# The scan's output written by VectorE straight into the tile that the output stage reads

### What does this kernel compute?

```python
def step(S, x):
    qt, kt, vt, bt, gt = x
    S = S * jnp.exp(gt)[..., None, None]
    kv = jnp.einsum('bhk,ebhkv->ebhv', kt, S)
    delta = (vt[None] - kv) * bt[..., None]
    S = S + kt[None, :, :, :, None] * delta[..., None, :]
    ot = jnp.einsum('bhk,ebhkv->ebhv', qt * scale, S)
    return (S, ot)
_, o = jax.lax.scan(step, S0, xs)
o = jnp.moveaxis(o, 0, 2)
core = jnp.einsum('ble,eblhv->blhv', w_full, o)
gate = _silu((h @ Wg).reshape(Bs, Ls, H, DV))
core = core * jax.lax.rsqrt(jnp.mean(core * core, axis=-1, keepdims=True) + 1e-05)
core = core * o_norm_weight * gate
return core.reshape(Bs, Ls, VDIM) @ Wo
```

### Which lines change?

VectorE writes `output` straight into `core_c`, a view of the same memory as `core` that holds 4 heads x 32 tokens on the partitions and the chunks along the row; `osb`, its stores and their semaphores go. The output stage reads that layout: the gate, which is computed by token tile, is stored to a new DRAM scratch by chunk (40 DMAs) and loaded back as one DMA over the place where the gate stood. ScalarE's copy after the transpose puts the columns back in token order. VectorE waits before chunk 1 until the second half of the inverses, which lies in the same memory, has been stored. The first `squares` moves ahead of the last two `output`s.

```diff
@@ -164,6 +164,7 @@
         GW_dram = nc.dram_tensor("GW_scratch", [4, NTOK, 24], F32, kind="Internal").ap()
         L_dram = nc.dram_tensor("L_scratch", [NC * SG * 4, C * C], F32, kind="Internal").ap()
         X_dram = nc.dram_tensor("X_scratch", [NC * SG * 4, C * C], F32, kind="Internal").ap()
+        G_dram = nc.dram_tensor("G_scratch", [128, NC, 128], F32, kind="Internal").ap()
         A_dram = nc.dram_tensor("A_scratch", [128, NC, SG * C], F32, kind="Internal").ap()
         P_dram = nc.dram_tensor("P_scratch", [NR, D], F32, kind="Internal").ap()
 
@@ -189,13 +190,14 @@
         kqs = [take(wreg, 1024 + 256 * q, 256).rearrange("p (h q n) -> p h q n", h=4, q=2) for q in range(2)]
         resid, ksd, ups = (take(wreg, 1536 + 512 * k, 512) for k in range(3))
         usb = [take(wreg, 3072 + 512 * q, 512) for q in range(2)]
-        osb = [take(wreg, 4096 + 128 * q, 128) for q in range(2)]
         sdec = take(wreg, 4352, 1024)
         qsum = [take(wreg, 5376 + 128 * q, 128) for q in range(2)]
         qtmp = take(wreg, 5632, 128)
         state4, sdec4 = (x.rearrange("p (s h e v) -> p s h e v", s=2, h=2, e=X) for x in (state, sdec))
 
         core = htf.rearrange("p (t n) -> p t n", t=TT)
+        core_c = htf.rearrange("p (c n) -> p c n", c=NC)
+        gate_c = hT[:, :, :].rearrange("p k n -> p (k n)").rearrange("p (t n) -> p t n", t=TT)
         sqb = wreg[:, 0:512]
         cstat = wreg[:, 512:592].rearrange("p (t h) -> p t h", t=TT)
         coreT = accf[:, 0:KC * NTOK].rearrange("p (k n) -> p k n", k=KC)
@@ -229,7 +231,7 @@
             "sm_mm", "lg_pre", "p_ok", "ab_pre", "ab_ok", "gw_ok", "gw_in", "vg_mm", "v_ok", "v_st0", "v_st1", "gt_ok", "gn_ok",
             "dec_mm", "dec_ok", "rg_ok", "dkq_ok", "kk_mm", "w_mm", "kk_rd", "at1_ok", "d_mm", "e_ok", "lt_ok", "at_ok", "lt_st0", "lt_st1", "at_st0", "at_st1",
             "l_in0", "l_in1", "x_ok", "x_st", "x_in0", "x_in1", "kv_in0", "kv_in1", "a_in0", "a_in1", "kqs", "q_sum", "wgam_ok", *(f"{x}{hh}" for x in ("ks_mm", "qs_ok", "r_ok", "u_mm", "u_ok", "up_ok", "su_mm", "sd_ok", "s_ok", "o_mm") for hh in range(2)),
-            "o_ok0", "o_ok1", "o_st0", "o_st1", "cn_a", "cn_b", "core_ok", "cT_mm", "cT_ok", "out_mm", "out_ok", "out_st0", "zeros", "dve2", "bn_std", "bn_pre")}
+            "o_ok0", "o_ok1", "g_st", "g_in", "cn_a", "cn_b", "core_ok", "cT_mm", "cT_ok", "out_mm", "out_ok", "out_st0", "zeros", "dve2", "bn_std", "bn_pre")}
         landed = [sem(f"landed{k}") for k in range(PGN)]
         block = ctx.enter_context(nc.Block())
 
@@ -277,10 +279,9 @@
             for name in ("wv", "wg", "wo"):
                 sp.dma_start(proj[name], io[name].rearrange("(k p) n -> p k n", p=128)).then_inc(S["wvg_in"], 16)
 
-            def by_chunk(dram, t, q, tile, n, done):
-
-                sp.dma_start(dram[:, 4 * t + q, :].rearrange("(h i) n -> i h n", h=4),
-                             tile[32 * q:32 * q + 32, :].rearrange("p (h n) -> p h n", h=4)).then_inc(done, 16)
+            def by_chunk(dram, t, q, tile, done):
+
+                sp.dma_start(dram[:, 4 * t + q, :].rearrange("(h i) n -> i h n", h=4), tile).then_inc(done, 16)
 
             for t in range(TT):
                 sp.wait_ge(S["kq_ok"], t + 1)
@@ -334,7 +335,13 @@
             for t in range(TT):
                 sp.wait_ge(S["v_ok"], t + 1)
                 for q in range(4):
-                    by_chunk(KV_dram[:, :, 128:256], t, q, dbuf[:, (t % 2) * D:(t % 2 + 1) * D], 128, S[f"v_st{t % 2}"])
+                    by_chunk(KV_dram[:, :, 128:256], t, q,
+                             dbuf[32 * q:32 * q + 32, (t % 2) * D:(t % 2 + 1) * D].rearrange("p (h n) -> p h n", h=4), S[f"v_st{t % 2}"])
+
+            for t in range(TT):
+                sp.wait_ge(S["gn_ok"], t + 1)
+                for q in range(4):
+                    by_chunk(G_dram, t, q, gate[32 * q:32 * q + 32, :, t * 128:(t + 1) * 128], S["g_st"])
 
             def inverses_out(hf):
                 sp.wait_ge(S["x_ok"], hf + 1)
@@ -371,32 +378,19 @@
                 load_attention(q, q)
 
             inverses_out(1)
-
-            last_tile = NC // 4 - 1
-
-            def store_output(j, r, c):
-
-                sp.wait_ge(S["o_ok0"], c + 1)
-                sp.wait_ge(S["o_ok1"], c + 1)
-                for h in range(4):
-                    sp.dma_start(core[32 * r:32 * r + 32, bass.ds(j, 1), 128 * h:128 * h + 128].rearrange("p t n -> p (t n)"),
-                                 osb[r % 2][32 * h:32 * h + 32, :]).then_inc(S[f"o_st{r % 2}"], 16)
-
-            def four_chunks(j, more):
-                for r in range(4):
-                    c, q, g = j * 4 + r, r // 2, j * 2 + r // 2
-                    if more and r % 2 == 1:
-                        sp.wait_ge(S["u_mm1"], c + 1)
-                        load_inverses(g + 2, q)
-                        sp.wait_ge(S["su_mm1"], c + 1)
-                        load_keys_values(g + 2, q)
-                        sp.wait_ge(S["o_mm1"], c + 1)
-                        load_attention(g + 2, q)
-                    store_output(j, r, c)
-
-            with sp.Fori(0, last_tile) as j:
-                four_chunks(j, True)
-            four_chunks(last_tile, False)
+            sp.wait_ge(S["g_st"], 16 * 4 * TT)
+            sp.wait_ge(S["vg_mm"], 2 * TT)
+            sp.dma_start(gate_c.rearrange("p t n -> p (t n)"), G_dram.rearrange("p c n -> p (c n)")).then_inc(S["g_in"], 16)
+
+            with sp.Fori(0, NC // 4 - 1) as j:
+                for q in range(2):
+                    c, g = j * 4 + (2 * q + 1), j * 2 + q
+                    sp.wait_ge(S["u_mm1"], c + 1)
+                    load_inverses(g + 2, q)
+                    sp.wait_ge(S["su_mm1"], c + 1)
+                    load_keys_values(g + 2, q)
+                    sp.wait_ge(S["o_mm1"], c + 1)
+                    load_attention(g + 2, q)
             for t in range(NT):
                 sp.wait_ge(S["out_ok"], t + 1)
                 sp.dma_start(io["out"][t * TP:min((t + 1) * TP, N), :], xt[0:min(TP, N - t * TP), t, :]).then_inc(S["out_st0"], 16)
@@ -699,8 +693,8 @@
 
             def core_back(t):
                 act.wait_ge(S["cT_mm"], t + 1)
-                nc.scalar.activation(coreT[:, :, t * 128:(t + 1) * 128], psum[:, t % 2, :].rearrange("p (k n) -> p k n", k=KC), ACT.Copy)\
-                    .then_inc(S["cT_ok"], 1)
+                nc.scalar.activation(coreT[:, :, t * 128:(t + 1) * 128].rearrange("p h (c i) -> p h c i", c=4),
+                                     psum[:, t % 2, :].rearrange("p (c h i) -> p h c i", c=4, h=4), ACT.Copy).then_inc(S["cT_ok"], 1)
 
             for t in range(TT):
                 act.wait_ge(S["cn_a"], t + 1)
@@ -1377,50 +1371,41 @@
                 nc.vector.tensor_tensor(state4[:, :, hh].rearrange("p s e v -> p s (e v)"), sdec4[:, :, hh].rearrange("p s e v -> p s (e v)"),
                                         psum[:, 4 * hh:4 * hh + 2, 256:512], ALU.add).then_inc(S[f"s_ok{hh}"], 1)
 
-            def output(c, q, hh, stored):
+            def output(c, q, hh):
 
                 v.wait_ge(S[f"o_mm{hh}"], c + 1)
                 v.wait_ge(S["q_sum"], c * 4 + (2 * hh + 2))
-                if stored is not None:
-                    v.wait_ge(S[f"o_st{q}"], stored)
-                nc.vector.tensor_tensor(osb[q][:, hh * 64:(hh + 1) * 64], psum[:, 4 * hh + 3, 0:64], qsum[q][:, hh * 64:(hh + 1) * 64], ALU.add)\
+                nc.vector.tensor_tensor(core_c[:, bass.ds(c, 1), hh * 64:(hh + 1) * 64].rearrange("p c n -> p (c n)"), psum[:, 4 * hh + 3, 0:64], qsum[q][:, hh * 64:(hh + 1) * 64], ALU.add)\
                     .then_inc(S[f"o_ok{hh}"], 1)
 
             def chunk(i, r, first):
                 c, q = i * 4 + r, (r - 1) % 2
-
-                stored = i * 128 + (-64, 0, 0, 64)[r]
-                if isinstance(i, int) and stored <= 0:
-                    stored = None
                 residual(c, r, i, 0)
                 if not first:
                     new_state(c - 1, 1)
-                    output(c - 1, q, 0, stored)
+                    output(c - 1, q, 0)
                 update(c, 0)
                 residual(c, r, i, 1)
                 new_state(c, 0)
                 if not first:
-                    output(c - 1, q, 1, None)
+                    output(c - 1, q, 1)
                 update(c, 1)
 
             for r in range(4):
+                if r == 1:
+                    v.wait_ge(S["x_st"], 32)
                 chunk(0, r, r == 0)
             with v.Fori(1, NC // 4) as i:
                 for r in range(4):
                     chunk(i, r, False)
-            output(NC - 1, 1, 0, 64 * (NC // 2 - 1))
-            output(NC - 1, 1, 1, None)
 
             st.n = base4 + 2 * NC
-            v.wait_ge(S["gn_ok"], TT)
+            v.wait_ge(S["g_in"], 16)
 
             def squares(t):
-                if t == 0:
-                    v.wait_ge(S["o_st0"], 64 * (NC // 2 - 2))
-                    v.wait_ge(S["o_st1"], 64 * (NC // 2 - 2))
```

(11 more changed lines are left out.)

### What does the profiler show before the change?

One profiled execution on the slowest core, in us unless ns is written; L12 is line 12 of the kernel. 1 busy time (PEld: TensorE's weight loads), 2 busy tenths in 40 slices (PEclk: granted clock), 3 DMA queues, 4 the chain that ended last, 5 costly groups with the idle time before them and its releaser, 6 DMA issues. The chain is left out here.

```text
span 1369.9 us, 26240 instructions
## 1 busy us (share of the span) xinstructions
PE 1173.0 (86%) x7702; PEld 540.5 (39%) x7702; DVE 864.6 (63%) x1580; ACT 499.6 (36%) x1131; POOL 528.2 (39%) x666
## 2 busy tenths in 40 slices
PE   6899999999999869999999997687990088888878
PEld 3333333333333224444444544354440055555544
DVE  4465666656666400554554575688999967777776
ACT  1154455555545401122222234555110045555531
POOL 1277777777777400000000000454221056666620
PEclk9999999999999879999999999777995589999999
DMA  5488888888888441200000314377214043444411
GB/s 186 152 255 257 260 271 255 255 263 270 256 258 276 140 184 57 67 0 0 1 0 4 119 40 66 86 171 172 62 39 130 0 128 70 94 83 82 83 39 67
DMA packets 214505, 178.07 MB, mean 130 GB/s; under 512 B 159935, under 2 KB 175551, under 8 KB 214434
## 3 DMA queue, kind: packets, MB, share of 16 engines
q1 hardware_dynamic: 187266, 90.38, 24.0%
q0 software_dynamic: 25920, 84.96, 20.1%
q10 hardware_dynamic: 1248, 1.91, 0.4%
HBM read 147.91 MB, written 26.64 MB: 127 GB/s over the span
## 5 line engine op out<-in xcount | busy, mean ns | idle before, releaser
L428 POOL DMA_INDIRECT arena<-P_scratch,arena x324 | 309.4, 955 | 112.1 <-issue 83.8
L754 PE MATMUL psum<-arena 128*128 128x512 f32 x648 | 309.1, 616 | 21.6 <-DVE arena L1115 15.1
L1115 DVE TENSOR_TENSOR arena<-psum,arena 128x512 f32<-128x512 f32 x324 | 215.3, 688 | 97.0 <-DMA arena<-P_scratch,arena 48.9
L527 ACT ACTIVATE arena<-arena 128x512 f32<-128x512 f32 x324 | 201.8, 630 | 201.7 <-DVE arena L1115 198.4
L754 PEld LDWEIGHTS psum<-arena 128*128 128x128 f32 x648 | 114.0, 191 | 219.2 <-DVE arena L1115 114.1
L434 POOL MEMSET accT<- 128x512 f32 x1 | 0.5, 525 | 296.5 <-DVE xt L1185 296.5
L937 PE MATMUL psum<-accT,arena 64*32 64x256 f32 x1280 | 55.9, 398 | 68.6 <-DVEq L1347 66.9
L823 PE MATMUL psum<-arena 128*128 128x512 f32 x240 | 108.0, 593 | 0.6 <-ACT arena L546 0.6
L828 PE MATMUL psum<-arena,hT 128*128 128x512 f32 x240 | 107.9, 592 | 0.0
L461 POOL TENSOR_TENSOR arena<-accT,arena 128x512 f32<-128x512 f32 x79 | 82.3, 1042 | 50.4 <-issue 50.4
L666 ACT ACTIVATE accT<-psum,arena 128x64 f32<-128x64 f32 x320 | 74.1, 314 | 54.7 <-PE psum L937 54.7
(11 more groups left out here) (208 smaller groups left out, 1680.5 us busy)
## 6 DMA issues: line engine op xcount, KB each, us to landing
arena<-ea_T SPq DMA_DIRECT2D x27, 768.0 KB, 6.1
arena<-P_scratch,arena POOLq DMA_INDIRECT x324, 3.9
L_scratch<-arena SPq DMA_DIRECT2D x40, 128.0 KB, 2.3
A_scratch<-arena SPq DMA_DIRECT2D x40, 128.0 KB, 1.7
arena<-KV_scratch SPq DMA_DIRECT2D x20, 256.0 KB, 3.1
accT<-X_scratch SPq DMA_DIRECT2D x80, 64.0 KB, 2.0
accT<-A_scratch SPq DMA_DIRECT2D x80, 64.0 KB, 2.6
arena<-wih_T SPq DMA_DIRECT2D x1, 3072.0 KB
```

Of the source, the lines that this page charges most:

```text
L428: nc.gpsimd.indirect_dma_start(pg[:, k % PGN, :], None, P_dram, bass.IndirectOffsetOnAxis(ap=srci[:, k:k + 1], axis=0)).then_inc(landed[k ...
L527: nc.scalar.activation(rl[:, k % RLN, :], pg[:, k % PGN, :], ACT.Relu).then_inc(S["relu_ok"], 1)
L754: nc.tensor.matmul(psum[:, k % RB, :], ea[:, k // LAST % 2, (k % LAST) * TP:(k % LAST + 1) * TP], a["w1e"], start=True, stop=True).then_in ...
L1115: nc.vector.tensor_tensor(pg[:, slot, :], psum[:, k % RB, :], pg[:, slot, :], ALU.add)\
```

### What were the times without the change?

| | before |
|---|---|
| median of 3 runs | 1369.6 us |
| the profiled execution's own time | 1371.85 us |
| its span in the trace | 1369.9 us |
| TensorE matmuls busy | 1173.0 us (86%) |
| VectorE busy | 864.6 us (63%) |
| GpSimd busy | 528.2 us (39%) |
| ScalarE busy | 499.6 us (36%) |
| DMA moved | 178.07 MB, 214505 packets |
| in the chain that ended last: SyncE's queue | 11% |
| the same: VectorE | 10% |
| the same: TensorE | 5% |

### What happened to the run time?

Faster: a run takes 0.51% less time than it did.

The changed kernel takes 1362.65 us (median of 7 runs, 1360.69 to 1365.12) against 1369.79 us before (7 runs, 1366.63 to 1373.23). The ratio is 0.9949, with a 95% interval of 0.9931 to 0.9967: 7.1 us less, between 4.5 and 9.5 us.

A forecast was written before the change was run, and what follows sets the result against it. SyncE's queue was taken to bound the scan, then the VectorE-TensorE recurrence at 5.00 us a chunk. Terms: -12.2 - 2 - 1 + 5 + 1 = -9.2 us, so 1360 us, range 1352 to 1367.

The forecast's parts named there:

- The main cause: Scan: SyncE's queue, four output stores per chunk taking 2.68 us to issue, sets the pace; next is the recurrence at 5.00 us.
- 18 pairs of chunks at 0.68 us: Scan from chunk 4 on: removing the stores and VectorE's wait for a staging tile saves 12.2 us.
- 2 us for a backlog in the first pairs: Scan's first pairs of chunks, where the backlog builds: an estimated 2 us more saved.
- The wait of chunk 1 for the store of the inverses: Scan start: chunk 1 must wait until the inverses' second half is stored from the tile VectorE now writes; 5.0 us lost.
- the gate's load: Ahead of chunk 4's block loads: 2.6 MB taking some 12 us, nearly over when chunk 4 needs them; 1 us charged.
- The 40 gate stores: Ahead of the first inverses' store: about 0.67 us each, 27 us, covered by SyncE's idle time from 1055.29 to 1096.55.
- The early squares: End of the scan: running the first squares before the last outputs saves about 1 us.
- The strongest way to the other side: Chunk 4: gate's load delays block loads, a full 12 us wait beside the 5 us, giving 1372 us; chance of slower 0.08.

### Why was the prediction right, and where it was not?

**The main cause was right.** The prediction was that SyncE's queue, with four output stores per chunk beside the block loads, sets the pace of the scan, and that without the stores the recurrence does (the work of VectorE and TensorE on the state that each chunk hands to the next). Before the change eight output stores and the block loads of two chunks took the queue 10.4 to 10.9 us, more than the 10.08 us that the recurrence needs; the prediction had said that they nearly fill the time. With the stores gone the 31 chunks from chunk 8 on take 156.16 us against 166.11 us, 9.95 us less, and that carries the measured 7.1 us. Leaving out just one of four stores in the kernel before does the same to that stretch (156.17 us), leaving out two does no more (156.17 us), and giving VectorE four staging tiles in place of two, with all stores kept, moved the whole time by only 0.15% (0.9970 to 1.0001): its wait moved to the block loads in the same queue.

**The size of the gain was too large: 14.2 us predicted on the scan from chunk 4 on, 10.95 us measured.** The terms were 18 pairs of chunks at 0.68 us, and 2 us for a backlog in the first pairs. A pair without waits takes 10.08 us, not twice the 5.00 us of the one chunk I had read, and the mean pair before took 10.72 us: 0.64 us. For the added 2 us the trace has 1.0 us, and the backlog is not shown to be its cause. Chunks 4 to 7 took 24.13 us before, 23.13 us after, and 24.01 us with one store of four left out, so the stores are hardly what slows them; short stops of TensorE (0.53 and 1.28 us before, 1.09 and 1.01 us after) are there in both kernels.

**The wait of chunk 1 for the store of the inverses was real, but read too long.** VectorE now writes where the second half of the inverses is stored from, so chunk 1 waits for that store. I charged 5.0 us, because SyncE issued its next DMA 12.35 us after that store. The trace of before says otherwise. VectorE wrote the second half of chunk 0's output just ahead of SyncE's first output store at 1108.90:

```profile
1108.51 0.22 DVE L1386 TENSOR_TENSOR arena<-psum,arena 128x64 f32<-128x64 f32 x1
```

SyncE was waiting for that output; the store had landed 8.3 us after its issue (9.7 us in the kernel after). After the change VectorE waited 2.79 us, and chunk 1 began 2.3 us later after the scan's start (8.72 against 6.41 us). With that store split in five, and only the first part waited for, the wait is gone and the profiled execution is 2.4 us shorter from the scan's start on.

**That the start cost about the 6 us charged in all is luck.** Chunk 4 began 5.46 us late, where 5 us for the wait above and 1 us for the gate's load had been charged, the latter as a guess. The parts are others: besides the wait, TensorE stopped for 3.27 us within a group of matmuls in chunk 2, where before it stopped for 1.62 us in chunk 3. The DMA packets of the traces show what such a stop waits for. Packets of 16 KB of the kind "instruction" keep step with TensorE's program, and in each of the eight profiled executions the stop ends 1.25 to 1.70 us after one of them has ended, so I read them as its code. After the change the packet came at 1113.40 us, 6.47 us after TensorE had reached the block of code before, while the gate's load was on its way (issued at 1104.95, landed 9.1 us later, not the 12 us assumed). With the gate's load moved behind the scan's loads it came after 2.58 us, TensorE did not stop there but for 1.62 us in chunk 3, as before the change, and the profiled execution was 1.0 us shorter from the scan's start on. So the gate's load most likely held up TensorE's code. It is not alone in that: the kernel with four staging tiles stopped for 2.72 us without a gate's load there, and the changed kernel with the stores put back, which has the load, stopped for no more than 1.55 us. No gain from moving the load shows in the timed medians: 1364.29 us with it moved, 1362.65 us without. The 40 gate stores cost nothing, as predicted: 19.53 us where 27 us had been estimated, and SyncE was idle for 26 us afterwards.

**The early squares won what was predicted, and it was lost again.** About 1 us was predicted for running the first squares of the output stage ahead of the last two outputs. TensorE's first transpose came 5.35 us after the last update began, against 6.54 us before: 1.2 us. Then the first product with `Wo` took 6.00 us where it had taken 4.60 us. The rows are those of the engines' busy time by stretch, of before (two) and after (two): start and end, us, busy us and instructions of the five engines, granted clock as a share, DMA share, GB/s.

```profile
1322.80:1326.80 4.00, 2.02 (x8) 1.62 (x9) 3.83 (x8) 0.69 (x2) 0.00 (x0) 0.50 0.00 0
1326.80:1331.40 4.60, 4.60 (x12) 2.07 (x11) 2.03 (x5) 0.69 (x2) 0.00 (x0) 0.78 0.00 0
```

```profile
1314.90:1318.80 3.90, 1.93 (x8) 1.53 (x9) 3.73 (x8) 0.69 (x2) 0.00 (x0) 0.50 0.00 0
1318.80:1324.80 6.00, 6.00 (x12) 2.56 (x11) 2.07 (x5) 0.69 (x2) 0.00 (x0) 0.60 0.00 0
```

TensorE had been idle ahead of its first transpose, for 4.92 us before and 3.73 us after, and the transposes run at a granted clock of 0.50, the lower level (1.2 GHz). The first product began at that level in both; its mean clock is 0.78 before and 0.60 after, so the higher level (2.4 GHz) came back later in it. The 1.4 us that this cost ate the 1.2 us. The other kernels have first products of 5.45 to 6.10 us, with the squares early or late, so among the eight it is the 4.60 us of before that stands apart, and the loss is not shown to come from the early squares.

**The sum.** -9.2 us were predicted; from the scan's start on the two traces show -10.95 + 5.46 + 0.15 = -5.3 us, another 1.26 us had arisen before the scan, and the timed medians differ by 7.1 us. What is left between the traces and the medians is within the 4.4 us by which the seven executions after differ, and the profiled one was the slowest of them. On the traces the misses add up to 3.9 us: the scan gained 3.25 us less than predicted, the early squares 1.15 us less, and the start cost 0.54 us less. That the measured time came nearer to the forecast than the traces do owes to terms that the prediction did not have, and is luck. The strongest way to the other side, the block loads held back by the gate's load for its full 12 us, did not happen (by the prediction's own terms it makes 1371.4 us, not 1372).

### What carries over to other kernels?

A queue of DMA issues is an engine with a busy time of its own: add its issues and gaps over one turn of the loop and compare the sum with the recurrence. If it is larger, taking off as many issues as bring it below the recurrence brings the whole gain (here one store in four), further ones bring nothing, and deeper buffers only move the wait. Before charging a wait to a DMA, look at when the DMA landed; the queue's next issue may have been waiting for something else.

### What did the runs show that was not expected?

- SyncE's loop seems to cost time of its own: eight stores and nine loads took 10.64 us on average in a loop with addresses from registers and 10.07 us written out with fixed ones, some of that spent waiting for the output. Writing the loop out in the kernel before was not tried; it might bring the gain of the change without its costs.
- TensorE waits for its own code. It stops within a group of matmuls that needs no further semaphore, for 1.55 to 3.27 us in chunk 2 or 3 in each of the eight profiled executions, and for 0.26 to 1.55 us at some other places up to chunk 7. The places are the same in all eight: after 3251, 3373, 3495, 3736 or 3857 of TensorE's matmuls, which lie, to within two, 256 or 512 of its instructions apart (weight loads and waits counted). All stand ahead of the first branch of its loop (at 1144.29 us before), and none comes back in the loop's later turns. Each stop ends 1.20 to 1.70 us after a 16 KB instruction packet has ended. Once TensorE had reached the first of these places, the next packet began 1.5 us later in five of the six executions where no other DMA ran in between, and 2.58 us later in the sixth; with the gate's load on its way it began 4.16 and 6.47 us later. The Trainium skill, "Runtime: NRT & Kernel Launch", section "Instruction fetch mechanics", says that an engine's code is refilled in blocks of 16 KiB, 256 instructions, and that crossing into the next is "mostly hidden". The trace agrees with the size and the spacing; the 3.27 us after the change were not hidden. No run moved the code or its loading, so this rests on the eight traces.
- Kernels whose profiled executions differ by up to 4 us from the scan's start on (262.93 to 267.07 us) are not told apart by their timed medians of 1361.87 to 1365.97 us, whose order is another one.
